# The last chunk's root made by ScalarE, and three of its eight output transfers issued by ScalarE

## The diff under test

For the last chunk alone, ScalarE takes over the root: behind its square it makes the logarithm of the mean square plus `EPS_YS`, and the exponential of minus one half of it. It loads the table for both before it waits for the product. VectorE waits for ScalarE instead of GpSimd, and GpSimd's `down(2)` goes. Of the eight transfers of that chunk SyncE issues the first five and ScalarE the last three, as a new last piece `send`. The pieces keep their order, and the constants have one column more.

```diff
@@ -168,6 +168,13 @@
         xri = [a[:, W0 + 336:W0 + 592].rearrange("p (r t b) -> p r t b", r=2, b=B) for a in areas]
         xt = [a[:, W0 + 592:W0 + 848].rearrange("p (r t b) -> p r t b", r=2, b=B) for a in areas]
 
+        SENT = 5
+
+        def stored(c, n):
+            s, b = divmod(n, B)
+            t0, r0 = c * TC + s * SUB, 32 * s + SUB * b
+            return out[b, t0:t0 + SUB, :], htok[r0:r0 + SUB, c, :]
+
         mags = scr[:, 0:UPW].bitcast(I32)
         rest = drdi[:].rearrange("p r t b -> p (r t b)")
         scales = [a[:, k * UPW // 2:(k + 1) * UPW // 2].bitcast(F16) for a in (x2T_sg, rest) for k in range(2)]
@@ -192,6 +199,7 @@
         r_ks, r_r, r_g, r_u, r_us, r_s, r_st, r_o = sems("r_", "ks r g u us s st o")
         o_sq, o_ms, o_me, o_rs, o_on, o_tr, o_of, o_att, o_res = sems("o_", "sq ms me rs on tr of att res")
         f_xn, f_xTp, f_xT, f_gu, f_sg, f_hid, f_y, f_sy, f_res, f_out = sems("f_", "xn xTp xT gu sg hid y sy res out")
+        f_ln, f_rt, exps_in = sem("f_ln"), sem("f_rt"), sem("exps_in")
         dve_done, pool_done = sem("dve_done"), sem("pool_done")
         p_u, p_one, p_sin, p_den, p_inv, p_drive = sems("p_", "u one sin den inv drive")
         N_CONST, N_SET = 2, 2
@@ -436,9 +444,8 @@
             root(1, 1)
             root(2, 1)
             down(1)
-            down(2)
-
-        def act_order(exps_, sines, copies, squares, trig, sides, negate, square, start, evac, diagonal, normalise, take_, taken, keys, values, opened, norms, gates, decays, expand, split, turned, recur, output, attend, hidden, down):
+
+        def act_order(exps_, sines, copies, squares, trig, sides, negate, square, start, evac, diagonal, normalise, take_, taken, keys, values, opened, norms, gates, decays, expand, split, turned, recur, output, attend, hidden, down, send):
             diagonal(0)
             diagonal(1)
             diagonal(2)
@@ -578,6 +585,7 @@
             hidden(2, 4)
             hidden(2, 5)
             down(2)
+            send()
 
         def pe_order(build, normalise, project, values, ab, convolve, opened, norms, spread, products, recall, solve, gain, answer, attend, second, hidden, down):
             build(0)
@@ -894,10 +902,8 @@
 
             def down(c):
                 sp.wait_ge(f_res, c + 1)
-                for s in range(NS):
-                    for b in range(B):
-                        t0, r0 = c * TC + s * SUB, 32 * s + SUB * b
-                        sp.dma_start(out[b, t0:t0 + SUB, :], htok[r0:r0 + SUB, c, :]).then_inc(f_out, 16)
+                for n in range(NS * B if c < NCH - 1 else SENT):
+                    sp.dma_start(*stored(c, n)).then_inc(f_out, 16)
 
             sp_order(second_range, projections, opening, closing, load, down)
             sp.wait_ge(f_out, 16 * NS * B * NCH)
@@ -1393,7 +1399,10 @@
 
             def down(c):
                 st = stat[:, c, 1]
-                dve.wait_ge(n_yr, 2 * c + 2)
+                if c < NCH - 1:
+                    dve.wait_ge(n_yr, 2 * c + 2)
+                else:
+                    dve.wait_ge(f_rt, 1)
                 dve.scalar_tensor_tensor(htok[:, c, :], ps[:, 0, :], st[:, 13:14], htok[:, c, :], ALU.mult, ALU.add).then_inc(f_res, 1)
 
             dve_order(begins, steps, phases, radii, fractions, drives, inverse, angles, lead, params, coefs, level, rows_, unpack, scale, normalise, take_, gates, expand,
@@ -1839,12 +1848,24 @@
 
             def down(c):
                 st = stat[:, c, 1]
+                if c == NCH - 1:
+                    tables(EXPLN)
                 act.wait_ge(f_y, c + 1)
                 act.activation(junk, ps[:, 0, :], ACT.Square, accum_out=st[:, 12:13]).then_inc(f_sy, 1)
+                if c == NCH - 1:
+                    act.wait_ge(f_sy, c + 1)
+                    act.activation(st[:, 12:13], st[:, 12:13], ACT.Ln, scale=1.0 / C, bias=tiny[:, 5:6]).then_inc(f_ln, 1)
+                    act.wait_ge(f_ln, 1)
+                    act.activation(st[:, 13:14], st[:, 12:13], ACT.Exp, scale=-0.5).then_inc(f_rt, 1)
+
+            def send():
+                act.wait_ge(f_res, NCH)
+                for n in range(SENT, NS * B):
+                    act.dma_start(*stored(NCH - 1, n)).then_inc(f_out, 16)
 
             tables(EXPLN)
             act_order(exps_, sines, copies, squares, trig, sides, negate, square, start, evac, diagonal, normalise, take_, taken, keys, values, opened, norms,
-                      gates, decays, expand, split, turned, recur, output, attend, hidden, down)
+                      gates, decays, expand, split, turned, recur, output, attend, hidden, down, send)
 
         @block.tensor
         def _(pe):
@@ -2131,7 +2152,7 @@
         "pair": parts, "minus": -1.0 * parts, "parity": p[:, None] % 2 == np.arange(2)[None, :], "after": p[:, None] % SUB > i[None, :], "beyond": -1000.0 * (p[:, None] % SUB > i[None, :]),
         "multiple": tiled(np.array(MULTIPLES)), "offs": turns, "offs_rad": (turns * TURN).astype(np.float32),
         "bias": tiled(np.concatenate([g["attn_dt_bias"], g["attn_b_bias"], g["attn_beta_bias"]])),
-        "tiny": tiled(np.array([EPS_L2, EPS_O, 0.0, math.log(0.25), 1.0])), "inverse_root": tiled(np.array([-0.5])),
+        "tiny": tiled(np.array([EPS_L2, EPS_O, 0.0, math.log(0.25), 1.0, EPS_YS])), "inverse_root": tiled(np.array([-0.5])),
     }
     host["consts"] = np.concatenate([a.astype(np.float32) for a in parts_.values()], axis=1)
     host["shift"] = np.stack([np.where(p < N, 4, 0), 28 - 4 * (p % 8)], axis=1).astype(np.int32)
```

More of the change, by code:

```diff
@@ L87, in program @@
         names = {"ident": P, "bd16": P, "upto": P, "taps": NM * TAPS, "pair": 2, "minus": 2, "parity": 2, "after": SUB, "beyond": SUB, "multiple": NK,
-                 "offs": 4, "offs_rad": 4, "bias": 3 * H, "tiny": 5, "power_": 1}
+                 "offs": 4, "offs_rad": 4, "bias": 3 * H, "tiny": 6, "power_": 1}
         consts = sb("consts", [P, sum(names.values())])
```

## The computation

```python
gate_up = jnp.einsum('bsh,oh->bso', x, w_gu)
gate, up = (gate_up[..., :I], gate_up[..., I:])
h = jax.nn.silu(gate) * up
y = jnp.einsum('bsi,hi->bsh', h, w_down)
rms = jnp.sqrt(jnp.mean(y * y, axis=-1, keepdims=True) + EPS)
return y / rms
...
h = _L0_tok_ref(...)
h = h + _L0_attn_ref(_layernorm(h, axis=-1), ...)
h = h + _L0_ffn_ref(_layernorm(h, axis=-1), ...)
```

## Baseline

| | |
|---|---|
| time, median of 3 runs | 307.84 us (307.56 to 307.99) |
| time of the profiled execution | 307.15 us |
| its span on the slowest core (all cores: 303.3 to 305.4 us) | 305.4 us |
| PE busy | 205.6 us (67%) |
| DVE busy | 209.4 us (69%) |
| ACT busy | 127.5 us (42%) |
| POOL busy | 68.0 us (22%) |
| chain that ended last: PE, DVE, ACT, POOL | 53%, 5%, 3%, 1% |
| output transfers | 24, 32.0 KB each, median 1.7 us from issue to landing |

### Its profile

One profiled execution on the slowest core, in us unless ns is written; L12 is line 12 of the kernel. 1 busy time (PEld: TensorE's weight loads), 2 busy tenths in 40 slices (PEclk: granted clock), 3 DMA queues, 4 the chain that ended last, 5 costly groups with the idle time before them and its releaser, 6 DMA issues.

```text
span 305.4 us, 9093 instructions; the slowest of 8 cores (303.3 to 305.4 us)
## 1 busy us (share of the span) xinstructions
PE 205.6 (67%) x3760; PEld 169.1 (55%) x3760; DVE 209.4 (69%) x517; ACT 127.5 (42%) x295; POOL 68.0 (22%) x123
## 2 busy tenths in 40 slices
PE   0000011029967389779366999999999989999990
PEld 0000011019956279658136997676899777499840
DVE  4999997846799999998989885648599223311100
ACT  2995111026997826365413500247962215221100
POOL 0888889980000100004012000032100000100000
PEclk9999999999999859769786999999999999999997
DMA  6897011010000000100002005200100000010001
GB/s 134 174 294 202 26 39 41 0 45 8 2 2 0 3 2 3 52 6 4 2 3 52 2 2 101 61 7 0 37 2 0 4 5 4 0 28 9 2 0 34
DMA packets 7401, 10.63 MB, mean 35 GB/s; under 512 B 2240, under 2 KB 4160, under 8 KB 7360
## 3 DMA queue, kind: packets, MB, share of 16 engines
q1 hardware_dynamic: 7360, 10.05, 13.4%
HBM read 9.26 MB, written 0.79 MB: 33 GB/s over the span
## 4 chain that ended last, share of the span: by engine, by line
PE 53%; DVE 5%; ACT 3%; issue 2%; POOL 1%; POOLq 0%; DVEq 0%; ACTq 0%
PE ps L1887 29%; PE ps L2074 10%; PE ps L2040 4%; PE ps L2014 2%; PE ps L2030 1%; PE ps L1996 1%; PE ps L2005 1%; DVE cv L1201 1%; PE ps L1957 1%; PE ps L1882 1%; PE ps L2031 1%; ACT xm L1823 0%; ACT arena L1802 0%; PE ps L1987 0%; DVE tab L1134 0%
## 5 line engine op out<-in xcount | busy, mean ns | idle before, releaser
L1887 PEld LDWEIGHTS ps<-x2T_sg,wgu 128*128 128x128 f32 x528 | 64.3, 199 | 6.7 <-issue 4.5
L1887 PE MATMUL ps<-x2T_sg,wgu 128*128 128x128 f32 x528 | 66.9, 284 | 0.8 <-ACT x2T_sg L1829 0.7
L1902 PE MATMUL ps<-tab 128*32 128x32 f32 x384 | 5.4, 214 | 49.0 <-DVE tab L1134 49.0
L2074 PE MATMUL ps<-wdn,hid 128*128 128x512 f32 x66 | 32.3, 605 | 0.0
L1902 PEld LDWEIGHTS ps<-tab 128*32 128x32 f32 x384 | 4.6, 125 | 49.7 <-DVE tab L1134 49.3
L1557 ACT ACT_TABLE_LOAD x22 | 28.2, 1283 | 1.1 <-PEq L2086 0.7
L1887 PE MATMUL ps<-xT,wqkv 128*128 128x128 f32 x192 | 27.9, 308 | 0.9 <-ACT xT L1670 0.9
L1887 PEld LDWEIGHTS ps<-xT,wqkv 128*128 128x128 f32 x192 | 26.7, 222 | 2.8 <-issue 1.4
L1526 POOL TENSOR_TENSOR stat<-stat,consts 128x1 f32<-128x1 f32 x6 | 3.8, 637 | 106.5 <-DVE stat L1190 106.4
L1838 ACT ACTIVATE x2T_sg<-ps 128x256 f32<-128x256 f32 (+1 forms) x18 | 6.6, 366 | 43.9 <-PE ps L1887 43.9
L1392 DVE TENSOR_TENSOR hid<-x2T_sg,ps 128x256 f32<-128x256 f32 (+1 forms) x18 | 7.1, 396 | 24.2 <-ACT x2T_sg L1838 24.0
(11 more groups left out here) (269 smaller groups left out, 469.5 us busy)
## 6 DMA issues: line engine op xcount, KB each, us to landing
wqkv<-in_wqkv SPq DMA_DIRECT2D x1, 2048.0 KB, 10.6
code<-in_dnp SPq DMA_DIRECT2D x5, 256.0 KB, 3.2
code<-in_gup SPq DMA_DIRECT2D x6, 192.0 KB, 3.6
wg<-in_wg SPq DMA_DIRECT2D x1, 1024.0 KB, 16.8
wo<-in_wo SPq DMA_DIRECT2D x1, 1024.0 KB, 6.9
out<-htok SPq DMA_DIRECT2D x24, 32.0 KB, 1.7
x2T_sg<-in_gus SPq DMA_DIRECT2D x24, 24.0 KB, 3.1
drdi<-in_dns SPq DMA_DIRECT2D x3, 128.0 KB, 4.0
```

The costliest lines, as they stand in the source:

```text
L1887: i = pe.matmul(dst, left(k), right(k), start=(k == 0), stop=(k == n - 1))
L1902: i = pe.matmul(out_[:, col:col + NB], left, right, start=True, stop=True)
L2074: i = pe.matmul(ps[:, 0, :], hid[:, k, :], wdn[:, k, :], start=(k == 0), stop=(k == KF - 1))
```

## Forecast, written ahead of the run

The prediction took the end to be set by a chain of single steps behind the last product. From 307.84 us it subtracted 0.3 for the root and 1.33 for the issues, giving 306.2 us, range 305.6 to 307.4.

## On the chip

New time over old: 0.9937, so faster.

| | before | after |
|---|---|---|
| time, median | 307.95 us (22 runs) | 305.89 us (22 runs) |
| ratio after/before, 95% interval | | 0.9937 (0.9921 to 0.9954) |
| time of the profiled execution | 307.15 us | 305.89 us |
| span of its slowest core | 305.4 us (core 1) | 304.1 us (core 4) |
| stretch A: last square's start to VectorE's start | 1.71 us | 1.28 us |

Stretches A and B are means over the eight cores of one execution, each read from that core's timeline and span. They differ between cores by at most 0.01 us for A and 0.11 us for B, while whole spans differ by 2.1 to 2.4 us. So they resolve what the times alone can't: they shrink by 1.81 us together, and the ratio with its interval gives 1.4 to 2.4 us. One of the 22 executions of each kernel (326.13 and 333.12 us) fell in a slower state and is left out of the ratio.

A forecast was written before the change was run, and what follows sets the result against it.

The forecast's parts named there:

- What bounds the kernel there: Behind the last chunk's last product: TensorE has no more work, and a chain of single steps sets the end.
- The issues: Last chunk's output transfers: SyncE's last of five issues begins 1.33 us earlier, ScalarE's three being done before.
- The root: Between last square and VectorE's start: ScalarE's logarithm and exponential replace GpSimd's two steps, 1.11 us to about 0.78, gaining 0.3.
- The table load: On ScalarE before the last square: the added 1.28 us can pass in its 4.87 us wait for TensorE, off the path.
- The last landing: At the kernel's end: last transfer begins at 303.3 us, lands within 2.1, ending the span at 305.4; it stays.
- The ways to lose it: At the last transfers: slower landings return part; or shared issue pace plus 1 us first-issue or closing cost, 308.5 us; slower 0.06.
- The sum: Whole kernel: 307.84 us less 0.3 for the root and 1.33 for the issues, about 306.2 us.

## Afterwards

### Why the prediction was right

**Main cause.** The change gains since the end of the kernel was a row of transfer issues on one queue, and three of the eight went to a second queue that issues at the same time. Call the tail what lies between the start of the last square and the end of the profiled span: 7.70 us before and 5.89 after, 1.81 less, as a mean over the cores. The larger part of it is behind the start of VectorE's add, 5.99 us before and 4.61 after, 1.38 less. With the split of issues alone, and the root left on GpSimd, the tail shrank by 1.39 us (306.26 us, ratio 0.9946, 0.9921 to 0.9971). With the root alone, and all eight issues on SyncE, it shrank by 0.43 us (307.17 us, ratio 0.9973, 0.9956 to 0.9990). The two add up to the 1.82 us of which the whole change (305.89 us) shows 1.81; the times themselves scatter too much to show the sum.

**What bounds the kernel there: right.** The prediction said that everything behind the last product lies in one chain that sets the end. The two parts added to within 0.01 us of tail, as links of one chain do.

**The issues: right, 1.33 us forecast, 1.38 measured.** Eight issues took 3.54 us and five take 2.17. The forecast took three issues at the mean of 0.44 us; the first of a row is shorter (0.32 us) and the others follow each other every 0.46 us, so three fewer are 1.38. It was the least certain term, as no issue by ScalarE was in the trace. ScalarE's three take 1.32 us beside SyncE's five. With those three issued by nobody the five took 2.16 us and the tail the same 5.89 us. With all eight on ScalarE they took 3.67 us, so it is not the other queue that is faster, but the two at once. The Trainium skill, "DMA: Bandwidth & Descriptors", section "Issuing engines are not separate DMA queues", says that issuing from several engines "will only save the time on the sequencer it takes to initiate the DMA", which it calls usually small relative to the DMA itself. The trace agrees on what is saved. Here it is not small: one issue holds its queue for 0.42 of the 1.7 us to its landing, and while landings overlap, issues of one queue don't, so that eight stood for 3.54 us.

**The root: right in kind, too small.** The prediction gave it 0.3 us, from 1.11 us between the end of the square and VectorE's start down to 0.78. Measured is 0.68 us, so 0.43 us is gained. The term that was mis-sized is the 0.25 us for the accumulator's read and the handovers: they take 0.18, with 0.02 to 0.04 us from one step to the next. The rest is the pair itself, 0.50 us on 128x1 where 0.53 was taken from 128x16.

**The table load: right.** It was to hide in ScalarE's wait of 4.87 us for the last product, and the early one adds nothing to the chain: 3.58 us of the wait are left. Moved behind the square it added all of its 1.28 us (tail 7.18 us, 307.16 us), more than the root gains.

**The last landing: misread, without effect.** The prediction took the end of the span for the landing of the last transfer, 303.3 + 2.1 = 305.4 us, with a maximum that covered two chunks. In the last chunk no landing took over 1.7 us, so the last piece landed at about 305.0, and 0.41 us pass behind it, in which SyncE leaves its wait and the engines exchange their last semaphores. The same 0.41 us are there after the change (303.7 to 304.1), and so is the last landing's 1.7 us. Both cancel, which is why the sum did not suffer.

**The ways to lose it: neither came.** One way was that two queues share the pace of issues, and that a queue of ScalarE that issued nothing before costs about 1 us in its first issue or in the closing. That 1 us was taken from no row. ScalarE's first issue took 0.39 us, less than its later ones, and time less span is 1.75 us in the profiled execution before and 1.79 after. The other was that transfers at twice the pace take longer to land. With five and three the last landing came 1.7 us behind its issue, as before. With four issues on each queue it came 1.8 us behind: from VectorE's start to the end that kernel took 4.36 us in its one execution (305.28 us), where the issues alone would have given about 4.2. So this worry has a small truth, and the split of five and three did not meet it.

**The sum.** 306.2 us was forecast and 305.89 measured. Of the 0.31 us between them, 0.13 are the root (0.03 of it since 0.33 was rounded down to 0.3) and 0.05 the issues; the rest is within the interval of the comparison. The tail, which is what the sum was about, shrank by 1.81 us where 1.63 was forecast.

### What to carry to other kernels

Where a kernel ends in a row of small transfers, read the issuing queue's own duration in the timeline: if it is longer than one transfer takes to land, a second engine that is idle by then should issue part of it, and the split is right when both queues land their last at about the same time (five and three left 4.61 us from the add to the end, four and four 4.36, eight and none 5.99). A step of 128x1 is nearly all fixed cost (ScalarE's logarithm took 0.295 us on it and 0.308 on 128x16), so count the handovers too and try the engine that made its input; but account for the table it needs, and load that while the engine waits for something else. Where a change acts on a tail of a few microseconds, compare the stretch from a fixed instruction to the end on all cores: it is repeatable to a tenth of a microsecond where whole times scatter by more than the effect (306.71 to 309.73 us for the kernel before, and a gain of 1.81).

### What the runs showed of the hardware

- An issue of a 32 KB transfer of 16 rows occupies a queue for 0.42 to 0.44 us, on SyncE (eight in 3.54 us) and on ScalarE (eight in 3.67 us); the first of a row takes 0.32 us on SyncE and 0.38 to 0.39 on ScalarE. Two queues at once moved 138 GB/s in the mean where one moved 71, and SyncE issued no more slowly for it (five took 2.17 us beside ScalarE's three, 2.16 without them). Whether an issue's time follows the number of rows or of bytes was not tried.
- The last transfer of the kernel landed 1.68 us behind the start of its issue with one queue (1.71 with all eight on ScalarE) and with five and three on two, and 1.80 us behind it with four and four (means over eight cores).
- From the last landing to the end of the span 0.41 us passed before and after the change, and 0.47 with all eight issues on ScalarE.
- On ScalarE a dependent step on 128x1 that waits for the step before it starts 0.02 to 0.04 us after that one's end. In the kernel before, the read of the accumulator ended 0.09 us behind the printed end of the square, at 298.34 us, and GpSimd started 0.16 us after that.
- A table load of 1.28 us directly between two dependent steps, from the set with `silu` to the one with the logarithm, cost 1.28 us and nothing more.
